# A state-space layer with feed-forward: casts moved between ScalarE and GpSimd, and a rewritten head

## What was changed

- Second casts: the bf16 casts of the middle parts of delta and of dx go from ScalarE to GpSimd (in tile 0 of the head to VectorE), and so does `u - 1` of the softplus (in the head to VectorE).
- `x_hat`, a scaled copy made by ScalarE and then transposed, is gone: TensorE multiplies by a diagonal matrix of the scales that GpSimd makes.
- dt and C come from one product of 128 rows (`PROJECT`), where C had a product of its own; several slots move.
- The head: the zero fills of GpSimd are cut into pieces of 1,024 elements; the parts of A get their own buffer (in `hidden`); the normalisation is a `scalar_tensor_tensor`; the queue's order is written out in `first_steps`; the 8 input units of chunk 0 are placed by ScalarE and VectorE in turn.

```diff
-    STATS_X, NORM_X, MAKE_HAT, TURN_X, SCALE_X = 0, 2, 5, 7, 8
-    PROJECT_DT_B, B_REST, B_MIDDLE, B_LAST, PROJECT_C, SUM_DT, TAKE_T = 12, 11, 13, 12, 14, 15, 15
+    STATS_X, NORM_X, TURN_X, SCALE_X = 0, 2, 7, 8
+    PROJECT, B_REST, B_MIDDLE, B_LAST, SUM_DT, TAKE_T = 13, 12, 15, 15, 15, 15
-    DX_REST, DX_MIDDLE, DELTA_FIRST, DELTA_MIDDLE = 8, 12, 8, 11
-    FIRST_INPUTS = (3, 3, 4, 5, 7, 9, 11, 12)
+    DX_REST, DELTA_FIRST = 9, 8
+    FIRST_INPUTS = (4, 4, 5, 6, 8, 9, 11, 12)
...
         def softplus_rest_of_u(eng, st):
             eng.wait_ge(*st.of(u_made, OLD))
+            eng.tensor_scalar(sp_c[:, :, :], sp_u[:, :, :], -1.0, None, ALU.add).then_inc(softplus_steps.handle, 1)
+            eng.wait_ge(*st.of(softplus_steps, OLD, 1))
             eng.tensor_tensor(sp_c[:, :, :], sp_c[:, :, :], sp_e[:, :, :], ALU.subtract)\
...
+        def rest_of_delta(eng, st):
+            eng.wait_ge(*st.of(delta_cast, OLD))
             eng.wait_ge(*st.of(softplus_steps, OLD))
             eng.tensor_tensor(sp_t[:, :, :], sp_t[:, :, :], delta_parts[:, 0, :, :], ALU.subtract)\
                .then_inc(delta_rest.handle, 1)
             eng.wait_ge(*st.of(delta_rest, OLD, 1))
+            eng.tensor_copy(delta_parts[:, 1, :, :], sp_t[:, :, :]).then_inc(delta_rest.handle, 1)
+            eng.wait_ge(*st.of(delta_rest, OLD, 2))
             eng.tensor_tensor(delta_parts[:, 2, :, :], sp_t[:, :, :], delta_parts[:, 1, :, :], ALU.subtract)\
                .then_inc(delta_rest.handle, 1)
+        def rest_of_dx(eng, st):
             eng.wait_ge(*st.of(dx_rest, OLD))
+            eng.tensor_copy(dx_parts[:, :, 1, :], dx_tok[:, :, :]).then_inc(dx_last.handle, 1)
+            eng.wait_ge(*st.of(dx_last, OLD, 1))
             eng.tensor_tensor(dx_parts[:, :, 2, :], dx_tok[:, :, :], dx_parts[:, :, 1, :], ALU.subtract)\
                .then_inc(dx_last.handle, 1)
...
# SyncE's queue; step() now runs from step 0 on, without its branches for steps before 0
+            def first_steps():
+                next_x(Step(-3))
+                write_a()
+                write_b(Step(-2))
+                load_a()
+                next_x(Step(-2))
+                load_b(Step(-1), 0)
+                write_dx(Step(-2))
+                write_delta(Step(-2))
+                sp.wait_ge(rows_zeroed.handle, 2)
+                load_dx(Step(-1), 0)
+                sp.wait_ge(*Step(-1).of(delta_written, 1))
+                load_delta(Step(0), 0, 0)
+                write_b(Step(-1))
+                load_b(Step(-1), 1)
+                load_dx(Step(-1), 1)
+                load_delta(Step(0), 0, 1)
+                next_x(Step(-1))
+                write_dx(Step(-1))
+                write_delta(Step(-1))
+                write_b(Step(0))
...
# TensorE
-                        last = pe.transpose(tr_ps[:, (2 + h) * P:(3 + h) * P], x_hat[:, h * P:(h + 1) * P],
-                                            ident[:, :])
+                        last = mm(tr_ps[:, (2 + h) * P:(3 + h) * P], x_ln[:, h * P:(h + 1) * P], root_diag[:, :],
+                                  start=True, stop=True)
...
-                        last = mm(proj_ps[0:RANK, 0:P], wx_sb[:, h, 0:RANK], xn_t[:, (r + LEAD) % 2, h, :],
+                        mm(proj_ps[:, 0:P], wx_sb[:, h, 0:RANK + NS], xn[:, h, :], start=(h == 0), stop=(h == H2 - 1))
...
# ScalarE
-                            act.activation(sp_c[:, :, :], sp_u[:, :, :], ACT.Identity, bias=minus_one[:, :])\
-                        act.activation(delta_parts[:, 1, :, :], sp_t[:, :, :], ACT.Copy).then_inc(delta_cast.handle, 1)
-                        act.activation(dx_parts[:, :, 1, :], dx_tok[:, :, :], ACT.Copy).then_inc(dx_cast.handle, 1)
-                    act.activation(x_hat[:, :], x_ln[:, :], ACT.Copy, scale=rstd[:, 1, 1:2])\
...
# VectorE
+            def place_first(s):
+                dve.wait_ge(input_filled.handle, s + 1)
+                dve.tensor_copy(state[:, 0, :, 1 + 2 * G * s:1 + 2 * G * (s + 1)],
+                                first_input_ps(s)[:, :].rearrange("p (t d) -> p d t", t=2 * G)
+                                ).then_inc(first_placed[1].handle, 1)
...
-                    dve.tensor_scalar(x_ln[:, :], x_in[:, :], moments[:, 0, 0:1], rstd[:, 1, 0:1],
-                                      ALU.subtract, ALU.mult).then_inc(normed.handle, 1)
+                    dve.scalar_tensor_tensor(x_ln[:, :], x_in[:, :], moments[:, 0, 0:1],
+                                             rstd[:, 1, 0:1].broadcast_to([P, D]), ALU.subtract, ALU.mult)\
+                       .then_inc(normed.handle, 1)
...
# GpSimd
-            def zero_rows():
-                for z in (delta_rows[:, :, :, :, :].rearrange("p k g q t -> p (k g q t)").bitcast(F32),
-                          dx_rows[:, :, :, :, :].rearrange("p k g q c -> p (k g q c)").bitcast(F32)):
-                    last = pool.memset(z, 0.0)
-                last.then_inc(rows_zeroed.handle, 1)
+            def zero(z, signal):
+                z = z.bitcast(F32)
+                for at in range(0, z.shape[1], 1024):
+                    last = pool.memset(z[:, at:at + 1024], 0.0)
+                last.then_inc(signal.handle, 1)
...
+                    pool.wait_ge(*st.of(rstd_made, LEAD))
+                    pool.wait_ge(*st.of(x_turned, LEAD - 1))
+                    pool.tensor_scalar(root_diag[:, :], ident[:, :], rstd[:, 1, 1:2], None, ALU.mult)\
+                        .then_inc(root_placed.handle, 1)
...
                 carry(st, 0, 0)
                 carry(st, 0, 1)
                 if old:
-                    delta_without_first(pool, st)
+                    rest_of_delta(pool, st)
...
-                if old:
-                    delta_without_middle(pool, st)
                 carry(st, 1, 0)
                 if old:
-                    dx_without_middle(pool, st)
+                    rest_of_dx(pool, st)
                 carry(st, 1, 1)
```

More of the change, by code:

```diff
@@ L93, in build @@
     SUM_G, BIAS_G, SUM_F, ADD_X1 = (9, 10), 10, 12, 11
-    assert H2 * NS == P and H2 * M == P and UC * TC == 1024
+    assert H2 * NS == P and RANK + NS == P and H2 * M == P and UC * TC == 1024
     ctx = ExitStack()
@@ L146, in build @@
         g_t = sb("g_t", [P, P])
+        a_parts = hidden[:, 0:3, :].rearrange("p n t -> p (n t)").bitcast(BF16)\
+                                   .rearrange("p (a h c) -> p a h c", a=3, h=H2)
+        a_exp = hidden[:, 3, :].rearrange("p (h n) -> p h n", h=H2)
         y_out = sb("y_out", [P, D])
@@ L202, in build @@
         input_placed = sig("input_placed", 16)
+        first_placed = [sig(f"first_placed{p}", 0) for p in range(2)]
         scanned = sig("scanned", 16)
@@ L230, in build @@
         e_made = sig("e_made")
-        u_made = sig("u_made", 2)
+        u_made = sig("u_made")
         ln_made = sig("ln_made")
         r_made = sig("r_made")
-        softplus_steps = sig("softplus_steps", 5)
-        delta_cast = sig("delta_cast", 2)
-        delta_rest = sig("delta_rest", 2)
+        softplus_steps = sig("softplus_steps", 6)
+        delta_cast = sig("delta_cast")
+        delta_rest = sig("delta_rest", 3)
         dx_turned = sig("dx_turned")
-        dx_cast = sig("dx_cast", 2)
+        dx_cast = sig("dx_cast")
         dx_rest = sig("dx_rest")
-        dx_last = sig("dx_last")
+        dx_last = sig("dx_last", 2)
         b_cast = sig("b_cast", 2)
@@ L496, in load_x, with next_x @@
                 sp.dma_start(x_in[:, :], x[tile * P:(tile + 1) * P, :]).then_inc(x_loaded.handle, 16)
+            def next_x(st):
+                sp.wait_ge(*st.of(normed, LEAD))
+                load_x(st.r + LEAD + 1)
+            def first_steps():
[19 more added lines that the diff above has]
+                write_b(Step(0))
             def step(st):
                 r = st.r
-                first = r == -1
                 load_delta(st, 1, 0)
[L502 to L506, removed]
+                load_b(st, 0)
                 load_dx(st, 0)
[L508 to L512, removed]
                 load_delta(st, 1, 1)
                 if is_tile(r + LEAD + 1):
[L516 to L521, removed]
+                    next_x(st)
                 if is_tile(r - 1):
@@ L531, in step @@
                     sp.dma_start(out[(r - 2) * P:(r - 1) * P, :], y_out[:, :]).then_inc(out_stored.handle, 16)
[L532 to L537, removed]
+                sp.wait_ge(*st.of(delta_written, 1))
+                load_delta(Step(r + 1), 0, 0)
+                if is_tile(r + 2):
                     write_dx(st)
                     write_delta(st)
[L540 to L543, removed]
+                if is_tile(r + LEAD):
                     write_b(Step(r + 1))
-                if not first:
-                    load_delta(Step(r + 1), 0, 1)
-            run_steps(step)
+                load_delta(Step(r + 1), 0, 1)
+            first_steps()
+            for i in range(TILES + LAG):
+                step(Step(i))
```

(68 more changed lines are left out.)

77 lines of the change are left out of this document (33 added, 44 removed).

## The computation

```python
def reference(x, ...):                       # x: 32 sequences x 512 tokens x 256
    x = x + mamba(layernorm(x))              # layernorm, then a second one with weights inside
    x = x + ffn(layernorm(x))
def mamba(x):
    xn = layernorm(x) * ln_w + ln_b
    dtr, B, C = split(xn @ w_xproj)          # 64 columns each
    delta = softplus(dtr @ w_dt + b_dt)      # per token and channel
    A = -exp(A_log)                          # 256 channels x 64 states
    h = exp(delta[..., None] * A) * h + (delta * xn)[..., None] * B[:, None, :]   # token after token
    y = einsum('bdn,bn->bd', h, C)
    return (y + x * Dp) @ w_out
def ffn(x):
    s = x @ Win + bin_
    g = einsum('btmh,mh->btm', relu(s[..., None] * W1 + b1), W2) + b2
    return g @ Wout + bout
```

## Where the time went without the edit

| what | value |
|---|---|
| time, median of 3 runs | 802.07 us (801.71 to 802.35) |
| the profiled execution | 801.48 us, span 799.7 us |
| busy: TensorE matmul / VectorE / ScalarE / GpSimd | 83% / 87% / 84% / 54% |
| scans on VectorE | 256 of 2420 ns, 609.7 us |
| chain that ended last: VectorE / ScalarE / issue / TensorE | 42% / 22% / 16% / 15% |
| the DMA engines | 20.4% of their time, 59 GB/s |
| granted TensorE clock, 60 to 80 us / 80 to 100 us / 140 to 720 us | 0.66 / 0.83 / 1.00 |
| the same TENSOR_TENSOR of 128 x 256 on GpSimd, at 58.50 us / at 449.89 us | 0.67 us / 2.70 us |

### Its profile

One profiled execution on the slowest core, in us unless ns is written; L12 is line 12 of the kernel. 1 busy time (PEld: TensorE's weight loads), 2 busy tenths in 40 slices (PEclk: granted clock), 3 DMA queues, 4 the chain that ended last, 5 costly groups with the idle time before them and its releaser, 6 DMA issues.

```text
span 799.7 us, 17038 instructions; the slowest of 8 cores (796.0 to 799.7 us)
## 1 busy us (share of the span) xinstructions
PE 665.6 (83%) x6592; PEld 345.0 (43%) x6592; DVE 698.2 (87%) x579; ACT 673.4 (84%) x1058; POOL 435.7 (54%) x261
## 2 busy tenths in 40 slices
PE   0437788889898888989898888989898889899895
PEld 0313444445444444535344444545344444444464
DVE  8416999998989899998989999998989999999991
ACT  1358898899998989899898989899898989898933
POOL 6304647392946648292855649293765749431310
PEclk9996899999999999999999999999999999999997
DMA  2222212221212222221222222211212222221000
GB/s 68 78 77 55 77 44 82 46 69 52 61 60 63 65 56 78 56 67 54 58 63 63 70 53 75 58 60 56 62 60 63 71 52 68 56 62 43 23 15 14
DMA packets 72145, 47.01 MB, mean 59 GB/s; under 512 B 56057, under 2 KB 62522, under 8 KB 71994
## 3 DMA queue, kind: packets, MB, share of 16 engines
q1 hardware_dynamic: 72066, 45.93, 20.4%
HBM read 34.18 MB, written 11.73 MB: 57 GB/s over the span
## 4 chain that ended last, share of the span: by engine, by line
DVE 42%; ACT 22%; issue 16%; PE 15%; SPq 2%; DMA 2%; ACTq 0%; POOL 0%; DVEq 0%; POOLq 0%
DVE state L968 35%; ACT state L757 7%; PE y_ps L622 6%; ACT decay L769 5%; ACT hidden L900 4%; PE input_ps L583 3%; PE exponent_ps L570 3%; DVE x_ln L1036 2%; DMA b_parts<-b_parts_sb 1%; DVE stats L1059 1%; ACT c_cols L822 1%; ACT xn_t L859 1%; ACT dx_parts_sb L843 1%; DVE dx_tok L1010 1%; DVE x L1056 1%
## 5 line engine op out<-in xcount | busy, mean ns | idle before, releaser
L968 DVE TENSOR_TENSOR_SCAN state<-decay,state 128x1040 f32<-128x1040 f32 x256 | 609.7, 2420 | 7.1 <-ACT decay L769 3.6
L757 ACT ACTIVATE state<-input_ps 128x1024 f32<-128x1024 f32 x252 | 282.0, 1119 | 55.8 <-PE input_ps L583 52.9
L622 PE MATMUL y_ps<-state,c_cols 128*32 128x128 f32 x3968 | 281.2, 411 | 37.6 <-DVE y_tok L984 35.2
L769 ACT ACTIVATE decay<-exponent_ps 128x1024 f32<-128x1024 f32 x252 | 263.2, 1045 | 4.5 <-PE exponent_ps L570 3.9
L570 PE MATMUL exponent_ps<-delta_rows,a_rows 128*128 128x256 bf16 x1008 | 156.1, 278 | 41.1 <-ACT decay L769 40.6
L622 PEld LDWEIGHTS y_ps<-state,c_cols 128*32 128x32 f32 x3968 | 124.3, 119 | 122.9 <-issue 91.3
L583 PE MATMUL input_ps<-dx_rows,b_rows 128*128 128x512 bf16 x504 | 155.8, 391 | 2.5 <-ACT state L757 2.5
L570 PEld LDWEIGHTS exponent_ps<-delta_rows,a_rows 128*128 128x128 bf16 x1008 | 86.8, 99 | 118.9 <-ACT decay L769 95.0
L1101 POOL COPY state<-state 128x64 f32<-128x64 f32 x56 | 49.0, 882 | 153.6 <-DVE state L968 153.6
L583 PEld LDWEIGHTS input_ps<-dx_rows,b_rows 128*128 128x128 bf16 x504 | 29.3, 98 | 112.3 <-issue 80.5
L377 POOL TENSOR_TENSOR delta_parts_sb<-sp_t,delta_parts_sb 128x256 bf16<-128x256 f32 x15 | 30.0, 2003 | 83.6 <-ACT delta_parts_sb L835 83.6
(11 more groups left out here) (129 smaller groups left out, 588.6 us busy)
## 6 DMA issues: line engine op xcount, KB each, us to landing
b_rows<-b_parts SPq DMA_DIRECT2D x128, 72.0 KB
dx_rows<-dx_parts SPq DMA_DIRECT2D x128, 72.0 KB
delta_rows<-delta_parts SPq DMA_DIRECT2D x256, 36.0 KB
b_parts<-b_parts_sb SPq DMA_DIRECT2D x64, 48.0 KB, 1.9
dx_parts<-dx_parts_sb SPq DMA_DIRECT2D x64, 48.0 KB, 2.0
delta_parts<-delta_parts_sb SPq DMA_DIRECT2D x32, 96.0 KB, 2.2
x_in<-in_x SPq DMA_DIRECT2D x16, 128.0 KB, 2.2
x_res<-in_x SPq DMA_DIRECT2D x16, 128.0 KB, 2.2
```

What stands on the lines that cost most here:

```text
L622: last = mm(y_ps[32 * g:32 * g + 32, 0:P], c_cols[:, kp, t, :], state[:, kp, :, 1 + G * (2 * s + n) + g], start=(s == 0 and n == 0), stop= ...
L757: act.activation(state[:, (k + 1) % 2, :, 1 + 2 * G * s:1 + 2 * G * (s + 1)], filled[:, :].rearrange("p (t d) -> p d t", t=2 * G), ACT.Cop ...
L769: act.activation(decay[:, s % 4, :, 1:W], exponent_of(st, k, s)[:, :].rearrange("p (d t) -> p d t", t=TC), ACT.Exp).then_inc(decay_made.ha ...
L968: dve.tensor_tensor_scan(stretch, decay[:, s % 4, :, :].rearrange("p d t -> p (d t)"), stretch, 0.0, ALU.mult, ALU.add).then_inc(scanned.h ...
```

## On the chip

New time over old: 0.988, so faster.

The changed kernel takes 792.5 us (median of 4 runs, 791.3 to 794.2) against 802.0 us: ratio 0.988, 95% interval 0.9868 to 0.9893, 9.5 us less. The whole gain is the head's. In the profiled executions the first scan starts at 56.07 us instead of 68.15, 12.1 us earlier, but from there to the end it takes 734.7 us instead of 731.6. These are the slowest cores of the two executions; the mean of their eight cores says the same (first scan at 55.1 instead of 66.8 us, then 734.0 instead of 731.3). The steady stage, from which the prediction took 15 us, gave nothing.

A forecast was written before the change was run, and what follows sets the result against it. The prediction took TensorE, ScalarE and VectorE as nearly balanced in the steady stage, with VectorE's scans ending last. It subtracted 15 us there and 16 us in the head: 802 - 15 - 16 = 771 us, range 753 to 789 us.

The forecast's parts named there:

- the steady stage: Repeated tiles of about 45.4 us: net 1 us off each of 15 tiles, 15 us in all.
- the head: Start of the kernel, up to the first scan at 68.15 us: 10 us plus another 6 us, 16 us gained.
- the wait for the cast of dx: VectorE before the dx residual, 1.6 us per tile: expected to vanish with the residual one slot later, behind a scan.
- GpSimd's new operations: Four per tile; the two ahead of GpSimd's first carry just fit, or cost a stall of about 1 us.
- a slack of 2.4 us: Before the change, GpSimd reaches its first carry at 447.33 us; the scan needing it starts at 449.79 us.
- The row taken as price: Profile row of a one-input GpSimd operation, 1.23 us, used to size the additions before the first carry.
- The strongest way named to a slower kernel: GpSimd's four added operations make the first carry late, 3 us in each of 15 tiles: 807 us; slower: 0.08.
- the normalisation of 10.43 us: VectorE in the head, beside GpSimd's fills: fills in pieces and another form bring it below 1 us, 10 us gained.
- The wait of 7.25 us for B's store: In the head: leaves the path as stores precede A's loads; part of another 6 us with dx's store and two engines.

## Looking back

### Why the prediction was right in direction and wrong in size

**The outcome and its cause.** The kernel became 9.5 us faster, where 31 us were forecast, 15 in the steady stage and 16 in the head (771 us, range 753 to 789). In the profiled executions the first scan starts 12.1 us earlier (56.07 instead of 68.15 us), and the steps behind it take 3.2 us more. The gain is the head. The steady stage has none: the wait that was to be won there is worth nothing by itself (moved away alone in the kernel before, it left the time at 802.0 against 802.2 us), and the operations that GpSimd took over made it late for a scan in most steps, 13.7 us of waits in 580.

**The step that failed: the wait for the cast of dx as 1.6 us a tile.** The prediction took VectorE's wait for that cast (18.8 us in 12 tiles) as time to be won. The kernel before with only this residual moved one slot later takes 802.0 us against 802.2: the wait vanishes and VectorE stands longer for the cast of B (24.9 us instead of 14.3) and for decays (5.0 us instead of 0.3), and its scans take a little longer. As the traces read, that cast is made when ScalarE, in alternation with TensorE, reaches its slot; VectorE's last scans of the step follow it, then the copy of y, for which TensorE waits (30.5 us between 140 and 720 us in the kernel before, 24.9 in the changed one). This is a loop, and a wait in it that is not its last gives nothing.

**GpSimd's new operations: mis-sized.** The prediction counted two operations of 1.2 us ahead of the first carry, within a slack of 2.4 us, or a stall of 1 us at most. They take 2.0 us (diagonal) and 2.9 us (subtraction), the carry comes 22.4 us after the step's first scan instead of 19.5, and the scan waits 1.5 us for it. The row taken as price, 1.23 us at 430.64, ran beside VectorE's short statistics operations (430.09 to 431.37 us) and not beside a scan; the same operation beside a scan took 2.80 us in the changed kernel. The strongest way named to a slower kernel had the mechanism (operations as long as a scan), though its row of 2.60 us was two copies, of 2.33 and 0.30 us; its price of 3 us for each of 15 tiles did not come, since GpSimd catches up as soon as VectorE waits: an operation of 2.6 us took 0.73 in the gap. That is also why the wait cannot be won by placing the carry earlier: with that one instruction moved ahead the kernel took 807.1 us, as the gap went, the last product came 2.3 us later, and TensorE waited for it.

**What binds.** With GpSimd relieved of two operations the kernel took 792.6 us, with B's residual one slot later 792.0, with both 786.2. Alone 0 and 0.5 us, together 6.3: two limits of nearly one length, GpSimd's row before the carry and the loop through the cast of B. With the subtraction of 1 alone back on ScalarE it took 790.0 us, so that GpSimd's relief also cost something on ScalarE. What stands behind the two is open. With both edits VectorE's waits fell from 37.0 to 17.0 us in 580, but its busy time rose from 540.0 to 559.7 us, as its scans took 2,483 instead of 2,427 ns: the gain went into longer operations, and VectorE is nearly full. The chain of that run also passes through B's store, which, ready only in slot 15 since the change, delays the loads of delta, and TensorE waits 7.2 us for these. No run took either away.

**The head: right in size within 4 us, by luck.** Forecast were 16 us, of which 10 from the normalisation of 10.43 us, measured 12.1; the parts are not those of the forecast. The normalisation does fall to 0.48 us, but fills in pieces and its new form, put alone into the kernel before, let the first scan start only 2.9 us earlier on the slowest core (4.8 in the mean of eight) and the time stay at 801.6 against 802.0 us; undoing both in the changed kernel costs 0.9 us, within the intervals. Two chains stood behind the same fills, B's (from the normalisation) and A's; freed alone, B's first cast waited 7.52 us for A's store, through the shared buffer. In the changed kernel both are free: A's parts are stored at 12.2 us instead of 19.0 (diagonal ahead of the fills, own buffer), B's rows are loaded at 22.7 instead of 33.8, and dx's at 35.0 instead of 44.2. The wait of 7.25 us for B's store left the path, as forecast, but one of 7.2 us for dx's store took its place; and the old order of A's loads and B's store, put back alone, took 791.0 us, so that this order was not the cause. From the first product of chunk 0 to the first scan it takes 13.6 us (42.51 to 56.07) instead of 16.7, with two engines placing it. The own buffer for A's parts, the diagonal ahead of the fills, the earlier load of dx and the two engines are what is left for the gain; this is read from the traces, and no run tested one of them alone.

### What to carry to other kernels

A wait in the chain is worth its length only if nothing else ends soon after it: before moving work, ask what each engine would wait for next, and try moving the waiting operation alone, which here needed one constant and told that 15 us of gain were not there. Where two loops are of one length, single edits look useless and have to be tried in pairs. Count an operation on GpSimd beside a busy VectorE as long as VectorE's instruction next to it, and not by a row that stands beside shorter ones; and expect that VectorE's own instructions get longer too.

### What the runs showed of the hardware

GpSimd's operations stretch beside VectorE's scans, and shrink when VectorE stops: the same 128 x 256 tensor_tensor takes 0.67 us in the head and 2.6 to 2.7 us beside scans. The scans stretch with it: most take 2.3 us, the four between 438.84 and 449.57 us of the kernel before, beside GpSimd's products, 2.60 to 2.79. The scan's inputs are two buffers in SBUF. The Trainium skill, page "SBUF — State Buffer", section "SBUF: two separate sides", says that the port pair shared by the two engines is an exclusive lock held for a whole instruction, by GpSimd or by a VectorE operation that runs in a two-port mode or has two SBUF inputs (these only against a GpSimd operation that reads SBUF). This case's traces agree with it for these: about one scan for one operation. One-input operations stretch as well: the normalisation of x1 on GpSimd took 1.23 us where VectorE made its short statistics (at 430.64 us of the kernel before) and 2.80 us where it scanned (at 417.63 us of the changed one).

In the other direction the fills held VectorE, but not as one instruction at a time: a tensor_scalar of 128 x 128 waited 10.36 us while 12 fills of 0.9 us ran one after the other, whereas casts of 128 x 64 in the changed kernel took 0.64 to 0.90 us, each ending with one such fill, and tensor_tensors of 128 x 64 between them 0.23 us. The same section of the Trainium skill has the lock held for one instruction, with the other engine blocked; 12 fills are more than that, and no run tells why.

The granted clock of TensorE fell at the start of some steps of the changed kernel, after TensorE had waited 1.8 us for y (windows of 5 us: window, length, busy time and count of PE, PEld, DVE, ACT, POOL, then the clock, the DMA share and GB/s):

```profile
368.00:373.00 5.00, 3.15 (x34) 1.14 (x25) 4.93 (x7) 3.30 (x5) 1.94 (x2) 0.92 0.07 15
373.00:378.00 5.00, 5.00 (x47) 2.45 (x45) 4.86 (x8) 4.16 (x6) 4.79 (x4) 0.74 0.19 48
```

Two products of the input took 1.03 us there instead of 0.60, as at the lower of its two levels, 1.2 instead of 2.4 GHz. In windows of 7 us at the starts of ten steps the clock was 0.76 to 0.86 in six; over whole steps it was 0.96 in seven and 1.00 in three. The four steps of 45.7 to 46.4 us are among the seven, but so are three of 45.1 to 45.2 us, and on core 4 a step of 45.7 us had no fall: the fall alone does not make a step long, and what does was not found.
